# Token attention on one Trainium2 core: another order of the exponentials within a set, and of the score matmuls that follow

### Which function is being tuned?

```python
def _L1_attn_ref(hidden_states, wq, wk, wv, wo, rel_bias):
    q = shape(hidden_states @ wq)
    k = shape(hidden_states @ wk)
    v = shape(hidden_states @ wv)
    scores = jnp.einsum('bhqd,bhkd->bhqk', q, k)
    scores = scores + compute_bias(rel_bias, S, S)   # constant far from the diagonal, on either side
    attn = jax.nn.softmax(scores.astype(jnp.float32), axis=-1).astype(scores.dtype)
    out = jnp.einsum('bhqk,bhkd->bhqd', attn, v)
    out = out.transpose(0, 2, 1, 3).reshape(B, S, N_HEADS * D_KV)
    return out @ wo
```

### What does the change do?

ScalarE's order within a set becomes: slots without a near tile first. The count that stands for "slot g is exponentiated" follows that order, TensorE's first score matmuls (L1406) take the slots in the order in which their PSUM banks come free, and the wait for the row of maxima moves from ahead of them to ahead of the second score matmuls. The second score matmuls, VectorE's near adds and the weighing keep their order.

```diff
+def slot_near(g):
+    c, j = divmod(g, PAIRS)
+    return any(near_cols(kt, c) for kt in KEY_PAIRS[c][j])
...
+        def exp_order(i):
+            return sorted(SETS[i], key=slot_near)
+
+        EXP_ORDER = [g for i in range(len(SETS)) for g in exp_order(i)]
+
+        def exp_done(n, g):
+            back, g = divmod(g, SLOTS)
+            return SLOTS * n + SLOTS * back + EXP_ORDER.index(g) + 1 + 2
...
             def score(n, a, slots):
-                for g in slots:
+                for g in sorted(slots, key=lambda g: EXP_ORDER.index((g - 2) % SLOTS)):
                     c, j = divmod(g, PAIRS)
-                    if j == 0:
-                        pe.wait_ge(s["row_in"], ROWS * BANDS * n + ROWS * (c + 1))
-                    pe.wait_ge(s["exp"], SLOTS * n + g + 1)
+                    pe.wait_ge(s["exp"], exp_done(n, g - 2))
                     for k in range(2):
                         pe.matmul(s_ps[:, 2 * (g % 2) + k, 0:BAND], k_hl[a][:, tile(KEY_PAIRS[c][j][k])], q_hh[a][:, chunk(c)],
                                   start=True, stop=False)
                 for g in slots:
                     c, j = divmod(g, PAIRS)
+                    if j == 0:
+                        pe.wait_ge(s["row_in"], ROWS * BANDS * n + ROWS * (c + 1))
                     for k in range(2):
...
             def weigh(n, a, g):
-                pe.wait_ge(s["exp"], SLOTS * n + g + 1 + 2)
+                pe.wait_ge(s["exp"], exp_done(n, g))
...
-                        for g in SETS[i]:
+                        for g in exp_order(i):
                             exponentials(n, a, g)
```

### Where does the old version spend its time?

The page is one execution under the profiler, slowest core; times in us unless marked ns, Lnnn a source line. Parts: engine busy times, 40 slices in busy tenths (PEclk is TensorE's granted clock), DMA queues, the critical chain, the costliest instruction groups (busy, mean ns, idle before and its releaser), DMA issues. The chain is left out here.

```text
span 2986.4 us, 49601 instructions
## 1 busy us (share of the span) xinstructions
PE 2727.9 (91%) x15596; PEld 1757.2 (59%) x15596; DVE 1875.3 (63%) x3389; ACT 1492.9 (50%) x2373; POOL 482.4 (16%) x594
## 2 busy tenths in 40 slices
PE   5887878679999999999999999899999986999999
PEld 5767768435555455455555555455555465888887
DVE  4444351446666666666666666566666646788887
ACT  2262351435455455455455555455455444555555
POOL 1001001312112112112112112012112002121122
PEclk9988889769999999999999999999999976999999
DMA  3341330520000000000000000000000000000000
GB/s 122 87 63 36 75 49 9 163 85 3 12 14 3 13 14 3 13 14 3 12 13 3 12 14 3 13 14 3 12 12 1 1 1 1 4 7 4 7 4 8
DMA packets 111408, 69.26 MB, mean 23 GB/s; under 512 B 79896, under 2 KB 105048, under 8 KB 110208
## 3 DMA queue, kind: packets, MB, share of 16 engines
q1 hardware_dynamic: 108608, 55.30, 8.0%
q0 software_dynamic: 2304, 10.77, 2.3%
q10 hardware_dynamic: 288, 0.48, 0.0%
HBM read 45.16 MB, written 22.10 MB: 23 GB/s over the span
## 5 line engine op out<-in xcount | busy, mean ns | idle before, releaser
L1530 ACT ACTIVATE a_p<-a_s,a_bias_s 128x768 f32<-128x768 f32 (+1 forms) x912 | 743.6, 864 | 684.6 <-DVE a_s L1567 625.2
L1598 DVE TENSOR_REDUCE a_tm<-a_m 128x6 f32<-128x768 f32 x864 | 827.3, 958 | 205.8 <-PE a_m L1395 189.0
L1421 PE MATMUL a_o<-a_p,a_v 128*64 128x384 f32 x3456 | 664.9, 501 | 0.0
L1406 PE MATMUL a_s<-a_q_hh,a_k_hl 128*128 128x384 f32 x1728 | 432.4, 362 | 25.1 <-ACT a_p L1530 20.5
L1395 PE MATMUL a_m<-a_k_hl,a_q_hh 64*128 64x384 f32 x1728 | 350.1, 401 | 51.5 <-DVE a_tm L1598 27.3
L1406 PEld LDWEIGHTS a_s<-a_q_hh,a_k_hl 128*128 128x128 f32 x1728 | 286.2, 189 | 118.4 <-ACT a_p L1530 95.5
L1421 PEld LDWEIGHTS a_o<-a_p,a_v 128*64 128x64 f32 x3456 | 205.8, 136 | 251.5 <-issue 248.2
L1395 PEld LDWEIGHTS a_m<-a_k_hl,a_q_hh 64*128 64x128 f32 x1728 | 164.5, 186 | 319.8 <-DVE a_tm L1598 292.9
L1567 DVE SCALAR_TENSOR_TENSOR a_s<-a_bias_s,a_s 128x155 f32<-128x155 f32 (+2 forms) x448 | 161.3, 363 | 230.7 <-PE a_s L1411 228.5
L1411 PE MATMUL a_s<-a_q_lm,a_k_hl 64*128 64x384 f32 x1728 | 281.5, 395 | 0.0
L1369 POOL TENSOR_TENSOR tok<-tok,a_ho 128x384 f32<-128x384 f32 x96 | 96.2, 1002 | 900.6 <-DVE a_ho L1619 900.6
(11 more groups left out here) (235 smaller groups left out, 3920.3 us busy)
## 6 DMA issues: line engine op xcount, KB each, us to landing
n_k<-qk_store SPq DMA_DIRECT2D x36, 192.0 KB, 6.1
n_q<-qk_store POOLq DMA_DIRECT2D x36, 192.0 KB, 9.0
v_store<-v_sb SPq DMA_DIRECT2D x6, 1152.0 KB, 5.1
a_v<-v_store SPq DMA_DIRECT2D x16, 432.0 KB, 3.9
e_wf<-w SPq DMA_DIRECT2D x3, 1536.0 KB, 10.6
a_q_lm<-max_store SPq DMA_DIRECT2D x192, 1.5 KB
t<-x SPq DMA_DIRECT2D x2, 1152.0 KB, 7.6
qk_store<-c_k_hi SPq DMA_DIRECT2D x12, 192.0 KB, 1.9
```

The source lines that it names most:

```text
L1406: pe.matmul(s_ps[:, 2 * (g % 2) + k, 0:BAND], k_hl[a][:, tile(KEY_PAIRS[c][j][k])], q_hh[a][:, chunk(c)], start=True, stop=False)
L1421: mm = pe.matmul(o_ps[k * HALF:(k + 1) * HALF, 0, 0:BAND], vh[a][:, KEY_PAIRS[c][j][k], :], probs[:, 2 * ring(a, g) + k, :], start=(j == 0 ...
L1530: ins = act.activation(probs[:, 2 * ring(a, g) + first:2 * ring(a, g) + last, :], s_ps[:, 2 * (g % 2) + first:2 * (g % 2) + last, 0:BAND], ...
L1598: dve.tensor_reduce(to, m_ps[:, :, 0:BAND].rearrange("p b (t x) -> p b t x", x=TILE), AX.X, ALU.max).then_inc(s["max_read"], 1)
```

### What were the times without the change?

| what | value |
|---|---|
| time, median of 3 runs | 2985.46 us (2984.9 to 2990.46) |
| the profiled execution's own time | 2988.21 us |
| its span | 2986.4 us |
| PE / PEld busy | 2727.9 us (91%) / 1757.2 us (59%) |
| DVE busy | 1875.3 us (63%) |
| ACT busy | 1492.9 us (50%) |
| POOL busy | 482.4 us (16%) |
| from 1500 to 1600 us: PE / DVE / ACT busy | 96.87 / 67.32 / 53.14 us |
| granted TensorE clock in that stretch | 1.00 |

### Faster or slower?

Run time went down by 0.68%.

The changed kernel takes 2965.43 us (2964.7 to 2967.79), the kernel before in the same series 2985.18 us; the ratio is 0.9932, with a 95% interval of 0.9915 to 0.995. The change makes it 0.7% faster, some 20 us.

The account below looks back on a forecast made before the run. TensorE was taken to bound the token attention, stalling behind each band's first set. Gains of 11, 6, 8 and at most 1 us sum to 26 us; less a quarter, 19 us, giving 2966 us, range 2952 to 2980 us.

Parts of the forecast that it names:

- What bounds: Token attention: TensorE nearly always busy and sets the pace; VectorE and ScalarE matter only where TensorE waits for a PSUM bank.
- The size of the waits: TensorE's weight loads of the full scores waited 106.7 us for exponentials in 258 waits, some 60 us true stalls.
- The head's first set, 0.7 us in 16 heads, 11 us: At a head's first set ScalarE starts about 0.7 us earlier, ahead of the near adds: 11 us over 16 heads.
- Bands 3 to 5, 0.12 us in 48 bands, 6 us: First sets of the 48 bands with projections, where the near piece is small: 0.12 us gained each, 6 us.
- Bands 1 and 2, 0.25 us in 32 bands, 8 us: First sets of the 32 bands 1 and 2: an estimated 0.25 us gained each, 8 us.
- A quarter, 7 us, taken back by VectorE: VectorE, at 67% with its in-order maxima, takes back a quarter of the 26 us sum, leaving 19 us.
- The moved wait, at most 1 us: Moving TensorE's wait for the row of maxima behind the first score matmuls gives at most 1 us.
- The feared way to end slower: Set 4's single slot waits for set 3's second exponential; 0.3 us stalls in 80 bands add 24 us, about 2999 us.

### Why was the prediction right, and where two of its terms missed?

The main cause: in the first set of each band ScalarE no longer waits for VectorE's near add before its first exponential, and TensorE's next score matmuls, taken in the same order, start that much earlier. With the new exponential order in those 96 of 480 sets alone the kernel took 2964.9 us, the whole gain (the full change 2965.43 us); with it in all sets but those it took 2986.93 us against 2984.2 us of the kernel before, none of it. With all orders as before and the near adds of those 96 sets left out it took 2957.66 us against 2986.88 us.

An interval, below, is the time from the start of one set's second score matmuls to that of the next set's; the sums over intervals are of one trace of each kernel.

- **What bounds.** The prediction said that TensorE sets the pace and that the exponentials matter only where TensorE waits for a PSUM bank, behind the first set of a band. That held. Of the 20.5 us that the attention's sets became shorter, all but 0.2 us lie in intervals that end at the first or second set of a band. The reason given, that only four weighing matmuls follow a first set, agrees with the trace (0.87 us of weighing there, 1.51 us for eight behind the second set), but no run varied it. The Trainium skill (Perfetto Trace Analysis, Optimization Strategy) says that one gap repeated on the engine that should be saturated can mean too little SBUF or PSUM for the next tile. The trace agrees with the pattern: the gap came back ahead of the second set of every band, at a wait for a score bank (0.70 us in the head read; each of the 80 other bands gave back 0.10 us or more). Here it was shortened without more room, by using the bank in another order.
- **The size of the waits.** The prediction took 106.7 us as waits of TensorE's weight loads alone and put 60 us of it down as true stalls. The 106.7 us are 89.1 us of weight loads and 17.6 us of matmuls, and so count part of the same waiting twice. None of the terms of the sum rests on it. With the change these waits fell by 34.6 us for 20.5 us of time; how much of the rest is true stalls was not measured.
- **The head's first set, 0.7 us in 16 heads, 11 us.** Measured: ScalarE starts 0.72 us after the second score matmuls instead of 1.45 us, the interval to the next set fell from 3.75 to 3.01 us in the head whose timeline was read (median over the heads 3.68 to 3.01 us), and band 0's part was 11.2 us. Of that, 2.3 us fell in three heads whose starts are disturbed by long gaps of TensorE (told in the last section); the other 13 heads gained 8.9 us, 0.68 us each.
- **Bands 3 to 5, 0.12 us in 48 bands, 6 us.** Measured 5.5 us, 3.07 to 2.96 us each. There the change took nearly the whole stall: with the near adds of the first sets left out altogether these intervals came only 0.02 us lower on average.
- **Bands 1 and 2, 0.25 us in 32 bands, 8 us.** This term missed: it was 3.6 us, 0.11 us each. The prediction doubled the gain of bands 3 to 5 with no row of such a band and no reason. The trace before shows the same small near add there as in band 5: 27 columns, 0.25 us, starting 0.48 us after the second score matmuls (0.49 in band 5). So with the change ScalarE started only 0.11 us earlier (0.66 instead of 0.77 us), as in band 5. The remaining wait there is ScalarE's two exponentials, 1.69 us, and its start: without the near adds ScalarE started 0.18 us earlier still than with the change, and the interval fell from 2.95 to 2.78 us.
- **A quarter, 7 us, taken back by VectorE.** This missed too: nothing was given back. All other sets together changed by 0.2 us, and VectorE's busy time was the same (1875.3 and 1875.7 us). The two misses, 4 and 7 us, had opposite signs; that the forecast of 2966 us came so near to 2965.43 us is luck.
- **The moved wait, at most 1 us.** With it put back the kernel took 2966.99 us, 1.6 us more, less than the measurement resolves and not shown to be within the 1 us. The traces hint at where such a part would lie: at the start of the twelfth head the two first intervals took 13.0 to 14.1 us together in the three kernels with the wait in its old place and 11.4 to 11.9 us in the four with it moved.
- **The feared way to end slower.** The prediction feared that the single slot of a band's last set would stall on the now later exponential. It did not: intervals that end at the fifth set changed by at most 0.04 us each on average.
- **What the prediction left out.** It did not say that ScalarE's order pays only with TensorE's. With TensorE's first score matmuls back in slot order the kernel took 3001.37 us, 0.55% slower than before the change: two matmuls that had run beside the second exponential then followed it, 0.34 us in each of 96 bands.

The busy shares would not have shown the gain: PE busy fell by 4.5 us while the span of the profiled execution fell by 23.3 us, so its share rose from 91% to 92%. The Trainium skill (Perfetto Trace Analysis, Identifying the Most-Contended Engine) says that matmul busy time is no good measure of how close TensorE is to roofline; the trace agrees so far that this share hardly moved. The matmuls are the same in both kernels, so the busy time that went (4.5 us in all, 6.2 us at the first score matmuls, 432.4 to 426.2) was most likely waits counted as busy. The idle time of TensorE's matmuls before the first scores fell by 13 us (25.1 to 12.1), the waits of their weight loads by 21.7 us (118.4 to 96.7).

### What carries over to other kernels?

An engine's waits are worth only what the bounding engine waits behind them: of ScalarE's idle time before, 625 us ended with a near add, and the 20 us that mattered sat in one set in five. With the change ScalarE still idled 642 us before its exponentials, 572 us of it now put down to TensorE's scores, so the name of the releaser says little of what can be gained. Look for the place in the cycle where the bounding engine has the least other work, measure the interval from one set to the next there, and reorder only there. When a producer's order is turned round, turn the consumer's too, or work that ran beside the producer's last step falls behind it.

### What did the runs show of the hardware that was not expected?

At the starts of three of the sixteen heads (the fourth, sixth and twelfth), which are those at which a hardware loop's second or third pass begins, TensorE's first two intervals took much longer than the usual 3.26 us and 3.62 or 3.75 us: 8.94, 10.22 and 14.09 us before, 9.79, 9.51 and 11.64 us after. The profile names nothing that releases it there: the waits stand under "issue", which is time with no releaser in the profile. The waits of TensorE between 1850 and 1870 us, in the kernel with the row wait put back:

```profile
PE a_m L1412 <- issue: 5.1, 2, 2.8
PEld a_s L1423 <- issue: 3.4, 1, 3.4
PEld a_m L1412 <- issue: 3.0, 1, 3.0
```

The gaps coincide with packets of the DMA queues of the kind "instruction". Of the larger one the first line has the packets, MB and share from 1850 to 1870 us, the second those from 1700 to 1850 us:

```profile
q8 instruction: 4, 0.07, 1.6%
...
q8 instruction: 7, 0.11, 0.7%
```

In all seven traces the packets of this queue lie 16 us or more apart throughout the token attention, and closer (0.4 to 7.7 us) only at these three heads' starts. That TensorE waits for these packets is suggested by this and not shown.

The granted clock fell to its lower level, 1.2 GHz, within microseconds of the gap at the twelfth head in all seven traces, at the sixth in five and at the fourth in three. Three stretches of the changed kernel, in the columns of length, busy time and count of PE, PEld, DVE, ACT and POOL, then the granted clock, the DMA engines' share and GB/s:

```profile
1853.00:1857.00 4.00, 4.00 (x27) 2.03 (x25) 2.48 (x4) 3.05 (x6) 1.04 (x2) 1.00 0.00 1
1857.00:1861.00 4.00, 1.96 (x13) 0.93 (x10) 1.01 (x3) 0.45 (x1) 0.74 (x1) 1.00 0.05 12
1861.00:1868.00 7.00, 5.47 (x19) 2.91 (x19) 2.80 (x6) 2.18 (x3) 0.00 (x0) 0.55 0.06 4
```

TensorE was busy for 1.96 of the 4 us before the clock fell. The intervals at the fourth and sixth heads' starts differ among the seven traces by more than 2 us with no pattern that follows the edits (8.44 to 11.25 us at the fourth), and the three account for the 2 us between the full change and the kernel with the new order in the first sets only. No run was made to find what makes them.
